# The front of an attention sublayer, from a phase of its own into the attention's loop

## What was changed

The front of batch b + 2 runs inside the four groups of batch b, a piece at a time; batches 0 and 1 run in eight empty groups ahead of the first. All its PSUM results go through bank 7. The four rotations, the combination's two halves and the normalisation are spread over the steps of the groups. The reciprocal deviation is computed by POOL, with a power in place of ScalarE's square root. Buffers of the split keep one batch instead of two, v keeps three batches instead of eight. On the DMA queue the max rows of a group now come before the loads of a later one, the gather of batch b + 2 is asked for in batch b, and a batch's parts are stored in the batch before. The routing of finished batches is cut into two functions and moved to other steps. The diff, cut to its core:

```diff
-        VA = cv([NT, HEADS, HD + 1])
+        VA = cv([V_RING * GT, HEADS, HD + 1])
...
+                for G in range(-EARLY, GROUPS):
+                    b, g = G // 4, G % 4
+                    if 0 <= G + 1 < GROUPS:
+                        max_rows(G + 1)
+                    if g == 0 and 2 <= b + 2 < NG:
+                        fetch(L - 1, (b + 2) // 2, b % 2)
+                    if g == 0 and batch(b + 1):
+                        store(b + 1)
+                    if 0 <= G + 3 < GROUPS:
+                        if g == 1:
+                            sp.wait_ge(s_qd, STORES * (b + 2))
+                        load(G + 3)
...
-                for r in range(NG):
-                    route(L + 1, r)
-
...
+                for b in range(-EARLY // 4, NG + 4):
+                    if batch(b - 4):
+                        route_send(L + 1, b - 4)
+                    if batch(b - 2):
+                        route_rows(L + 1, b - 2)
+                    if batch(b + 1):
+                        rotate(b + 1)
+                    if batch(b + 2):
+                        deviations(b + 2)
+
...
+                def front_rows(b):
+                    act.wait_ge(s_tr, rows0(L) + b + 1)
+                    act.activation(XT[:, 0, :], bank(7), ACT.Copy).then_inc(s_xt, 1)
+
+                def high_part(b):
+                    act.wait_ge(s_rot, b + 1)
+                    if b > 0:
+                        act.wait_ge(s_qd, STORES * b)
+                    act.activation(QP[:, 0], QF[:, :, :], ACT.Copy).then_inc(s_hi, 1)
+
+                def middle_part(b):
+                    act.wait_ge(s_r1, b + 1)
+                    act.activation(QP[:, 1], QR[:, :, :], ACT.Copy).then_inc(s_mid, 1)
...
                         exp(G, j, 0)
+                    if j == 0 and g == 2 and batch(b - 1):
+                        out_rows(b - 1)
+                    if j == 1 and 0 <= G + 1 < GROUPS:
+                        negmax(G + 1)
+                    if has_e:
                         exp(G, j, 1)
...
+                    if j == 3 and g == 2 and batch(b + 2):
+                        front_rows(b + 2)
...
+                    if j == 0 and g == 0 and batch(b + 1):
+                        high_part(b + 1)
+                    if j == 1 and g == 0 and batch(b + 1):
+                        middle_part(b + 1)
...
+                def turn_front(b):
+                    pe.wait_ge(s_xs, rows0(L) + b + 1)
+                    for a in range(GT):
+                        mm = pe.transpose(bank(7, P * a, P * a + P), XS[:, b % 2, a, :], ident)
+                    mm.then_inc(s_tr, 1)
+
+                def project_front(b, n):
+                    if n == 0:
+                        pe.wait_ge(s_xt, rows0(L) + b + 1)
+                    pe.matmul(bank(7), wt(("wq", "wqr", "wk", "wkr")[n]), XT[:, 0, :], start=True, stop=True)\
+                      .then_inc(s_proj, 1)
+
+                def values_front(b):
+                    for a in range(GT):
+                        mm = pe.matmul(bank(7, P * a, P * a + P), XT[:, 0, P * a:P * a + P], wt("wv"),
                                        start=True, stop=True)
                     mm.then_inc(s_proj, 1)
...
+                    if j == 1 and g == 0 and batch(b + 1):
+                        pe.wait_ge(*read)
+                        values_front(b + 1)
+                        read = (s_va, b + 2)
...
+                    if j == 2 and g == 2 and batch(b + 2):
+                        if read:
+                            pe.wait_ge(*read)
+                        turn_front(b + 2)
+                        read = (s_xt, rows0(L) + b + 3)
+                    if j > 0 and g == 3 and batch(b + 2):
+                        pe.wait_ge(*read)
+                        project_front(b + 2, j)
+                        read = (s_rope, 4 * (b + 2) + j + 1)
...
+                    if j == 3 and g == 2 and batch(b + 2):
+                        project_front(b + 2, 0)
+                        read = (s_rope, 4 * (b + 2) + 1)
...
+                def combine_front(b, k):
+                    f = ffn_of(L - 1)
+                    if k == 0:
+                        dve.wait_ge(s_yin[b % 2], 32 * (NG // 2 * f + b // 2 + 1))
+                    for j in range(GT):
...
+                        chain(ins)
                     else:
-                        normalise(L, i, u, (s_tr, i * 2 + (NG * L + u - 1)))
-
...
+                        ins.then_inc(s_comb, 1)
+                        dve.wait_ge(s_comb, NG * f + b + 1)
+                        group_stats(b * GT).then_inc(s_st1, 1)
+
+                def norm_front(b):
+                    normalise(L, b // 2, b % 2, (s_rs1, b + 1))
+
+                def rope(b, n):
+                    dve.wait_ge(s_proj, 5 * b + n + 1)
+                    if n == 0 and b > 0:
+                        dve.wait_ge(s_lo, b)
+                    to, bias, turn = ((QF, "bq", rc), (QT, "bqr", rs), (QF, "bk", rc), (QT, "bkr", rs))[n]
+                    dve.scalar_tensor_tensor(out=to[:, n // 2, :], in0=bank(7), scalar=wt(bias), in1=turn,
+                                             op0=ALU.add, op1=ALU.mult).then_inc(s_rope, 1)
+
+                def values_front(b):
+                    t0 = b % V_RING * GT
+                    dve.wait_ge(s_proj, 5 * b + 5)
+                    if b >= V_RING:
+                        dve.wait_ge(s_av, 4 * (b - V_RING) + 4)
...
+                def step(G, j):
                     b, g = G // 4, G % 4
+                    has_m = 0 <= G + AHEAD < GROUPS
+                    if j == 1 and g == 0 and batch(b + 1):
+                        values_front(b + 1)
+                    if j == 1 and g == 1 and batch(b + 2):
+                        combine_front(b + 2, 1)
+                    if j == 3 and g == 1 and batch(b + 2):
+                        norm_front(b + 2)
+                    if j == 1 and g == 2 and batch(b - 1):
+                        residual(b - 1)
+                    if j == 2 and g == 2 and batch(b - 2):
+                        choose(b - 2, 1)
+                    if g == 3 and batch(b + 2):
+                        rope(b + 2, j)
+                    if has_m:
+                        maxima(G + AHEAD, j, 0)
+                    if j == 1 and 0 <= G - 2 < GROUPS:
+                        normalised(G - 2)
+                    if has_m:
+                        maxima(G + AHEAD, j, 1)
+                    if j == 3 and has_m:
+                        negmax(G + AHEAD)
+                    if j == 1 and g == 0 and batch(b + 2):
+                        combine_front(b + 2, 0)
+                    if j == 3 and g == 1 and batch(b - 2):
+                        choose(b - 2, 0)
+                    if j == 0 and g == 3 and batch(b - 2):
+                        choose(b - 2, 2)
+                    if j == 2 and g == 3 and batch(b - 2):
+                        choose(b - 2, 3)
+
+                dve.wait_ge(s_yc, TILES0[ffn_of(L)])
+                dve.memset(bank(6), 0.0).then_inc(s_av0, 1)
+                chain(dve.memset(VA[:, :, :, HD:HD + 1], 1.0))
```

More of the change, by code:

```diff
@@ L60 @@
 AHEAD = 2
+V_RING = 3
+EARLY = 8
+LATE = 16
 XCHUNKS = 4
@@ L235, in build @@
         AT = cv([SEQ])
[L236 to L237 removed]
+        QF = cv([2, SEQ])
         QT = cv([2, SEQ])
[L239 to L241 removed]
+        QR = cv([2, SEQ])
+        QP = cv([PARTS, 2, SEQ], BF16)
         cv = Carver()
@@ L293, in build @@
         s_hi, s_r1, s_mid, s_lo = sem("hi_part"), sem("rest1"), sem("mid_part"), sem("lo_part")
-        s_qd = [sem(f"qk_parts_stored{u}") for u in range(2)]
+        s_qd = sem("qk_parts_stored")
+        s_st1, s_rs1 = sem("front_stats_ready"), sem("front_rstd_ready")
+        s_xs2, s_tr2, s_xt2 = sem("batch_rows_ready"), sem("batch_rows_transposed"), sem("batch_rows_copied")
+        s_av0 = sem("av_bank_cleared")
         s_va, s_fill = sem("v_copied"), sem("stack_filled")
@@ L358, in dev0, with rows0, batch @@
         def dev0(L):
-            return sum(0 if hidden_route(j) else NG if fused(j) else 1 for j in range(L))
+            return sum(0 if hidden_route(j) or SUBLAYERS[j] == ATTN else NG if fused(j) else 1 for j in range(L))
+        def rows0(L):
+            return NG * sum(not hidden_route(j) for j in range(L))
+        def batch(n):
+            return 0 <= n < NG
         class Chain:
@@ L499, in load, with max_rows @@
                                      again(rows[:, upper], times)).then_inc(s_hi_in[z], 16)
-                sp.wait_ge(s_fill, 2)
[L502 to L522, removed]
+                def max_rows(G):
+                    r = G % QK_RING
+                    sp.wait_ge(s_nmt, G + 1)
+                    for k in range(2):
+                        sp.dma_start(QS[M_ROW + k:M_ROW + k + 1, r].rearrange("o h (a t) -> o (h a) t", t=P),
+                                     NMT[16 * k:16 * k + 16, :]).then_inc(s_nmi[r], 16)
+                sp.wait_ge(s_fill, 2)
```

(145 more changed lines are left out.)

115 lines of the change are left out of this document (36 added, 79 removed).

## The program it belongs to

```python
x = x + 0.5 * _L0_ffn_ref(_layernorm(x), ...)     # 8 experts, top 2
x = x + _L0_attn_ref(_layernorm(x), ...)          # the change acts here
x = x + 0.5 * _L0_ffn_ref(_layernorm(x), ...)
x = x + 0.5 * _L1_ffn_ref(_layernorm(x), ...)     # 16 experts, top 2, capacity
x = x + _L1_attn_ref(_layernorm(x), ...)          # linear attention
x = x + 0.5 * _L1_ffn_ref(_layernorm(x), ...)

def _L0_attn_ref(x, Wq, bq, Wk, bk, Wv, bv, Wo, bo):   # 16 heads of 8
    q = (x @ Wq.T + bq).reshape(B, L, H, hd)
    k = (x @ Wk.T + bk).reshape(B, L, H, hd)
    v = (x @ Wv.T + bv).reshape(B, L, H, hd)
    q = _apply_rope(q, cos, sin)
    k = _apply_rope(k, cos, sin)
    scores = jnp.einsum('bqhd,bkhd->bhqk', q, k) / np.sqrt(hd)
    attn = jax.nn.softmax(scores, axis=-1)
    out = jnp.einsum('bhqk,bkhd->bqhd', attn, v).reshape(B, L, D)
    return out @ Wo.T + bo
```

## Where the time went without the edit

| | |
|---|---|
| median of three runs | 1907.95 us |
| the profiled execution's own time | 1911.8 us |
| span of its trace | 1909.7 us |
| busy: PE, VectorE, ScalarE, POOL | 1237.9, 941.1, 650.0, 695.8 us |
| chain that ended last: PE, VectorE, DMA | 42%, 22%, 13% |

### Its profile

How to read it: one execution, slowest core, us unless ns; L and a number is a source line. 1 busy time by engine, 2 the same in 40 slices (tenths; PEclk the granted TensorE clock), 3 DMA queues, 4 the chain that set the end, 5 groups by cost and what they waited for, 6 DMA issues and landing times.

```text
span 1909.7 us, 22371 instructions
## 1 busy us (share of the span) xinstructions
PE 1237.9 (65%) x7326; PEld 782.1 (41%) x7326; DVE 941.1 (49%) x2775; ACT 650.0 (34%) x1196; POOL 695.8 (36%) x837
## 2 busy tenths in 40 slices
PE   2319993515898888888827995226995365219991
PEld 1209892302122222222216895224774254207771
DVE  5523336828777778767422333862222766421214
ACT  1104441202576656656603442112331122103330
POOL 3634444415001331233262543462554001643552
PEclk9999996757799989999958998557998696559996
DMA  9436771222111221111006764213442100123425
GB/s 188 85 107 199 214 220 45 82 83 77 57 65 61 66 66 65 67 66 65 20 27 188 223 208 141 69 59 117 138 137 72 58 1 12 47 98 112 133 94 148
DMA packets 151106, 189.96 MB, mean 99 GB/s; under 512 B 18064, under 2 KB 118800, under 8 KB 150992
## 3 DMA queue, kind: packets, MB, share of 16 engines
q1 hardware_dynamic: 132688, 150.89, 27.2%
q0 software_dynamic: 18304, 37.65, 6.0%
HBM read 133.88 MB, written 54.33 MB: 99 GB/s over the span
## 4 chain that ended last, share of the span: by engine, by line
PE 42%; DVE 22%; DMA 13%; issue 7%; SPq 5%; POOL 5%; another core or an unknown queue 3%; ACT 3%; POOLq 0%; DVEq 0%
PE PS L945 13%; PE PS L956 12%; DMA arena<-arena 6%; PE PS L1015 4%; PE PS L1034 4%; DMA arena<-dispatched 4%; DVE arena L1579 3%; DVE X L1294 3%; DMA YC<-expert_out 3%; POOL dispatched L567 2%; DVE XS L1326 2%; PE PS L932 2%; PE PS L1023 2%; DVE BST L1253 2%
## 5 line engine op out<-in xcount | busy, mean ns | idle before, releaser
L575 POOL DMA_INDIRECT expert_out<-arena x316 | 302.4, 957 | 382.4 <-DVE arena L1497 313.8
L729 ACT ACTIVATE arena<-PS,arena 128x256 f32<-128x256 f32 (+1 forms) x440 | 239.9, 566 | 423.8 <-PE PS L945 407.5
L1579 DVE TENSOR_REDUCE arena<-PS 128x2 f32<-128x1024 f32 x256 | 304.8, 1221 | 101.3 <-PE PS L1025 89.1
L774 ACT ACTIVATE arena<-PS 128x512 f32<-128x512 f32 x512 | 278.0, 596 | 134.6 <-PE PS L1015 107.8
L945 PE MATMUL PS<-arena 128*128 128x256 f32 (+2 forms) x1136 | 303.7, 415 | 0.0
L956 PE MATMUL PS<-arena 128*128 128x128 f32 x2528 | 300.5, 274 | 3.5 <-DVE arena L1497 3.5
L956 PEld LDWEIGHTS PS<-arena 128*128 128x128 f32 x2528 | 297.1, 192 | 8.4 <-issue 4.2
L567 POOL DMA_INDIRECT dispatched<-arena x192 | 185.4, 966 | 300.8 <-DVE arena L1396 174.3
L1497 DVE TENSOR_TENSOR arena<-PS,arena 128x256 f32<-128x256 f32 (+1 forms) x110 | 59.5, 541 | 426.2 <-PE PS L956 413.5
L945 PEld LDWEIGHTS PS<-arena 128*128 128x128 f32 x1136 | 199.9, 195 | 77.7 <-issue 63.4
L1015 PE MATMUL PS<-arena 96*128 96x512 bf16 x512 | 171.6, 404 | 24.0 <-DMA arena<-arena 10.9
(11 more groups left out here) (197 smaller groups left out, 1305.5 us busy)
## 6 DMA issues: line engine op xcount, KB each, us to landing
arena<-experts SPq DMA_DIRECT2D x110, 578.0 KB
YC<-expert_out SPq DMA_DIRECT2D x64, 256.0 KB
arena<-qk_parts SPq DMA_DIRECT2D x128, 96.0 KB
arena<-dispatched SPq DMA_DIRECT2D x32, 322.5 KB
arena<-dispatched SPq DMA_DIRECT2D x78, 129.0 KB
arena<-qk_parts SPq DMA_DIRECT2D x32, 288.0 KB
qk_parts<-arena SPq DMA_DIRECT2D x16, 384.0 KB, 3.3
dispatched<-ZERO SPq DMA_DIRECT2D x16, 322.5 KB
```

What stands on the lines that cost most here:

```text
L575: pool.indirect_dma_start(YK, bass.IndirectOffsetOnAxis(ap=ID[:, r, s:s + 1], axis=0), YS[:, r, s, :], None).then_inc(s_yo[r], 16)
L729: act.activation(HT[:, c % PAIR, q, 0:S * P], hidden_chunk(S, q), func, bias=WE[:, r, 2 * DFF + q:2 * DFF + q + 1]).then_inc(s_g, 1)
L774: act.activation(PT[:, G % 2, j, k, :], bank(4 + k % 2), ACT.Exp, scale=float(1.0 / np.sqrt(HD))).then_inc(s_exp, 1)
L1579: dve.tensor_reduce(MX[:, G % 2, head:4:2, a], PS[:, 1024 * w:1024 * w + 1024].rearrange("p (a b) -> p a b", a=2), AX_X, ALU.max).then_inc ...
```

## A guess before measuring

It took the front as bound by latency between engines and the loop as paced by PE's matmul queue. An earlier start (-100 us) plus six moved batches (+72 us) gave -28 us, with a small drain gain: 1875 us, 8 in 10 between 1820 and 1922.

## Measured

Run time went up by 4.2%.

| | before | after |
|---|---|---|
| median of ten runs | 1906.98 us (1895.62 to 1912.33) | 1984.99 us (1975.51 to 1996.44) |
| span of the trace | 1909.7 us | 1982.2 us |
| first score matmul | 483.0 us | 386.3 us |
| last score matmul | 950.3 us | 1031.6 us |
| loop, from first to last | 467.3 us | 645.3 us |

The change makes the kernel slower: the ratio is 1.0417, with a 95% interval of 1.0392 to 1.0443. The loop begins 96.7 us earlier and is 178.0 us longer; behind the last score matmul 950.6 us are left where 959.4 us were left before. That is -96.7 + 178.0 - 8.8 = 72.5 us, the difference of the spans.

A forecast was written before the change was run, and what follows sets the result against it.

The forecast's parts named there:

- the term for the waits: Loop: gathered rows used in the group that asks for them, and loads behind the store; 5 us per batch.
- the way to the other side: Loop: loads behind max rows, 3 us late in 32 groups, add 96 us, near 1970 us; slower by over 0.3%: 0.21.
- the start: Front ahead of the loop: only batches 0 and 1 remain, 75 to 85 us; first scores 95 to 105 us earlier.
- The six moved batches: Front work moved into the loop: 6 x 12 = 72 us in all, exposed work plus waits.
- the 7 us of work: Loop, per moved batch: PE and VectorE pass two buffers back and forth; 7 us counted as exposed.
- PE's part of the work: Loop, per moved batch: 4 projections of 512 columns and 4 of 128, some 5 us with transposes.
- The gather's wait: Loop: gathered rows asked for and used in one group, transfer 4.19 to 12.28 us; within 5 us of waits per batch.
- a few us: Drain, behind the loop: a few us gained, beside the -28 us of start and loop.
- the sum: Whole kernel: -100 us of earlier start + 72 us of loop = -28 us, a few us gained in the drain: 1875 us.

## Review

### Why the prediction was wrong

The prediction was 1875 us, faster; the kernel took 1984.99 us, slower, which the range of 1820 to 1922 us does not hold.

The main cause is the place of the loads on one DMA queue. The change issues them last: in every group behind the max rows, and in one group of four also behind the gather and the store. The kernel before issued the loads of its loop first. With the loads put back ahead of all these, and all of the front left in the loop, the kernel took 1873.32 us, 0.9789 of the kernel before beside it; with only the max rows put ahead of the loads in the kernel before, that one took 2061.15 us, 1.0767 of it. So the order costs more than the whole change loses, and the rest of the change is a gain. How much of the loss in the changed kernel goes to the max rows and how much to the store in front of the loads, no run splits.

The step that failed is the term for the waits. The prediction charged 5 us a batch for the gathered rows and for loads behind the store, and nothing in its sum for loads behind the max rows; that stood only as the way to the other side, as 3 us of lateness in each of 32 groups, 96 us in all, ending near 1970 us. The way was the right one, and the price per group was too low: the new order alone lengthened the loop of the kernel before by 151.6 us, 4.7 us a group, and in the changed kernel the loop was 120.5 us shorter with the loads first (524.8 in place of 645.3 us), 3.8 us a group. The 3 us had no working behind them; what the prediction did not see is a circle: late loads hold PE's first maxima of a group, the transposition of the next group's maxima stands behind these in PE's order, the max rows wait for that, and the next loads wait for the max rows. Once round took 19.2 us in the trace (521.75 to 540.99 us), against 13.9 us from one group's loads to the next group's in the kernel before. In the group with the store it took 26.7 us (475.95 to 502.63 us), since the store waits for POOL's last part of the split and the loads for the store. PE's wait for loads was 188.0 us, and 27.7 us with the order put back. Moving the transposition ahead of PE's wait for loads, with the queue untouched, brought 1934.70 us, a ratio of 1.0112 in place of 1.0417: opening the circle there gave about half of what putting the loads first gave.

That the order closes a circle could have been read from the program; its length only in part. In the trace of the kernel before, the nine loads of a group took 6.2 us to issue (715.85 to 722.09 us), but PE did not stand for them, so their way to landing does not show. The max rows behind them landed 8.6 us after their issue at the latest (718 to 774 us; the median was 4.6 us). As an estimate, a load that took as long as that would make 6.2 + 8.6 = 14.8 us, already over the 13.9 us of a group, and a transposition and a copy come on top.

Of the other terms the start held: the first scores were to come 95 to 105 us earlier, and came 96.7 us earlier. The six moved batches were to cost 72 us of loop, 7 us of exposed work and 5 us of waits each; with the loads first they cost 57.5 us (524.8 less 467.3 us). With the loads first and the gather asked for two groups earlier the loop was 42.0 us longer than before, 7.0 us for each of the six, but that this meets the 7 us of work is in part luck: PE then stood 36.4 us for max rows, against 10.9 us in the kernel before, so the 42.0 us are not work alone. And PE's part of the work had been put too low, at some 5 us a batch with four projections of 512 columns; the trace of the changed kernel has eight of these records to a batch, as before, and 40.1 + 13.1 + 6.1 us for projections, values and transposes of eight batches are 7.4 us a batch. The gather's wait was real, 36.9 us of VectorE with the loads first, but asking for it earlier was worth only 15.5 us of loop, 2.6 us a batch. In the changed kernel itself VectorE waited only 7.7 us for gathered rows, 7.5 us of it ahead of the loop: beside the late loads this wait did not show.

With the loads first the kernel took 40.0 us less than the kernel before beside it (1873.32 against 1913.27 us), where the prediction had 33 us (1907.95 to 1875 us). By the traces that is 94.2 us of earlier start, 57.5 us of longer loop and 3.3 us gained behind it, against 100, 72 and a few us in the sum. So the sum priced a kernel with the old order, and its total came so close because a start and a loop that were both put too large partly cancel.

### What to carry to other kernels

An in-order DMA queue is an engine like the others: before moving an issue ahead of another, ask what the one in front waits for, and whether that leads, through the in-order queues of the compute engines, back to the one behind; if so, add up the circle once round, with issue and landing, and compare it with the period of the loop. Issue what waits for nothing first. The Trainium skill, page "DMA: Bandwidth & Descriptors", section "Rules for kernel authors", advises to issue a DMA early and to wait for its semaphore late; the traces agree, since with the loads issued last PE stood 188.0 us for them, and 27.7 us with the loads issued first.

### What the runs showed of the hardware

Small transfers behind larger ones on their queue landed later. The max rows (two transfers of 4 KB) took a median of 2.6 us and up to 8.9 us from issue to landing behind the loads, in the loop of the kernel before (488 to 920 us; in four groups of it, 718 to 774 us, the median was 4.6 us), and 1.8 us and up to 3.3 us ahead of them, in the loop of the changed kernel (422 to 998 us). With the order alone changed in the kernel before, the figures were those of the changed kernel, 1.8 and 3.3 us.

```profile
DMA to landing us min/median/max: 1.7/2.6/8.9
...
DMA to landing us min/median/max: 1.7/1.8/3.3
```

The Trainium skill, page "DMA: Bandwidth & Descriptors", section "Queues, rings and completion order", says that on each DMA engine descriptors are consumed in ring order; these medians agree with it. So the new order did bring the max rows in sooner. What it gave there was small beside what it cost: PE's waits for max rows, 10.9 us in the kernel before, were no longer among its waits, and its wait for loads was 188.0 us.

The loads took long with DMA engines mostly idle: in the changed kernel the chain shows 9.72 us from the issue of the last but one (530.52 us) to its landing, and in these 9.72 us the 16 DMA engines were busy for a share of 0.18, about three of them at a time on average, and moved 66 GB/s (windows: busy us by engine, granted clock, DMA share, GB/s).

```profile
530.52:540.24 9.72, 7.17 (x40) 2.09 (x39) 8.21 (x12) 6.46 (x12) 6.91 (x17) 1.00 0.18 66
```

With the max rows put ahead of the loads in the kernel before it was the same: 9.71 us from 608.86 us on, at a share of 0.17. Most of these loads repeat rows of their source two or three times; whether that keeps them to a few DMA engines was not tried.
